# Four consecutive edges on a partition, streamed lists, and record loads issued by ScalarE

## The chip, the cores and the metric

The program runs on one core of a Trainium2 chip, as one launch. The metric is the device time of one execution in microseconds. The kernel before takes 4705.12 us in the median of three executions (4696.44 to 4706.55). The core has five engines that run their own instruction streams and meet at semaphores: TensorE (PE in the profile; its weight loads are PEld), VectorE (DVE), ScalarE (ACT), GpSimd (POOL) and SyncE (SP). DMAs are issued by SP and ACT (q1 and q10 in the profile, hardware queues) and by POOL (q0; all gathers and scatters by index).

## The reference

A graph of N = 100000 nodes with 64 channels and E = 25000 edges (`src`, `dst`, sorted by `dst`) passes through four layers, each of them `x = x + layer(h)`, `h = max(layernorm(x), 0)`:

```
L0: y = relu(A_hat h W3' + b3);  A_hat y W4' + b4       A_hat: normalised adjacency with self loops
L1: expm(-t L) h, four substeps of a Taylor series of 20 terms; one application is
        v <- scale * segment_sum(edge_w * v[dst], src)
L2: segment_sum, segment_max and segment_mean of edge_attr (E x 32) over src, u;  relu(. W1 + b1) W2 + b2
L3: segment_max over dst of relu([x_i, x_j - x_i] W' + b)
```

With 25000 edges over 100000 nodes most nodes have no edge at all; the kernel treats the nodes without an edge in bulk and those with one through the edges.

## The kernel before, in words

An edge array is cut into 50 chunks of CE = 500 edges, four edges for each of P = 125 partitions (U = 4). `chunk_rows` (L108) says which: edge u x 125 + p of a chunk lies on partition p, as its u-th of four. A row of 64 floats is 256 bytes, so a chunk is loaded or stored in 500 pieces. `fwd` (L221) turns a chunk by four TensorE transposes into [64, 500] with edges in order along the columns, so that running sums along a segment are scans on VectorE; `back` (L248) turns it back. Loops over chunks are written by `pipeline` (L191): each engine has a `turn(m, k)` in which it does its part of chunk k and of chunks ahead or behind; two buffers (b = k % 2) alternate. The order of the instructions is that of the code; nothing reorders them.

The stages in order of time: setup (constants, tables filled with zeros, histogram); the first convolution, with a counting sort of the edges by `src` beside it; the second convolution, which also writes each edge's record (8 header words, 32 attributes, 64 channels; `rec`, PAYW wide) to its sorted place, `sorted_edges`; a mask stage, which loads the record heads `recs` in sorted order (L1287) and derives masks and list positions; the first series term; lists; the Taylor tail; l2; a patch of the rows that have edges; the last layer. Beside the second convolution and the first term run the nodes without edges (`nodes`, tiles `n_*`).

Lists: from the second term on only few edges have a nonzero term. List k holds the records of the edges of term k. The list stage goes over it in pairs of tiles of UL x 125 records (UL = 4 for k=2, 2 for k=3 and 4, 1 for k=5); the number of pairs is known at run time only. For each pair SP loads records and their neighbours' owners (L1569); VectorE makes indices; POOL gathers the terms (L1579); VectorE multiplies; TensorE transposes; VectorE scans; POOL scatters the records of the next list (L1586), the new terms (L1593), and adds them into `series` (L1595).

l2 (from L1883): SP loads attributes, `series` and `base`; TensorE turns attributes and counts (L2009, L2010); VectorE scans sums and maxima (L1957, L1960) and means; TensorE multiplies (L2015, L2020) with ScalarE's relu (L1990) between; VectorE adds up; SP stores two tables and POOL scatters rows (L716).

Second convolution, SP and ScalarE: `load_rec` (L1127 to L1133) is called by SP's turn for chunk k + 1, once the record buffer's scatter has ended; ScalarE's `record` (L1218) copies the place index and the header words for chunk k + 1; POOL scatters the record when both are there.

## Time and profile before

| | |
|---|---|
| median of three executions | 4705.12 us |
| profiled execution | 4696.1 us |
| its span | 4694.3 us |
| TensorE busy | 2673.4 us (57%) |
| VectorE busy | 2899.6 us (62%) |
| ScalarE busy | 977.8 us (21%) |
| GpSimd busy | 3313.0 us (71%) |
| HBM read, written | 178.86 MB, 144.05 MB |

The profile is of one execution. Times are microseconds from the start of the span. "Busy" counts the instructions proper of an engine; an issue of a DMA by SP or ACT is not counted, an indirect DMA of POOL is, for as long as POOL makes its descriptors. "Idle before" is the time in which the engine did nothing ahead of an instruction, and what ended it; "issue" means that the profile shows nothing that it waited for. A share of a DMA queue is the time that its packets took, as a share of sixteen engines' time. Since the stages have different limits, the share over the whole span says little; the views below are of single stages.

### The profile page before, as it was taken

What the parts mean: (1) busy time and instruction counts of PE and PEld (TensorE: products, weight loads), DVE (VectorE), ACT (ScalarE), POOL (GpSimd) and SP (SyncE); (2) the same over time, 40 slices, a digit from 0 to 9 for tenths busy, and PEclk for the clock granted to TensorE, in tenths of its full rate; (3) what the DMA queues carried; (4) which work ended last, traced back from release to release, by engine and by line L of the source; (5) the groups of instructions that cost most, each with busy time, mean ns of one, the idle gap of its engine ahead of it and who ended that gap; (6) DMA issues with size and microseconds to landing.
All of it is one profiled execution on the core that took longest, in us unless ns stands there. A gap on an engine that the chain in (4) does not pass through costs nothing. (4 is left out here: it accounts for less than half of the span.)

```text
span 4694.3 us, 50586 instructions
## 1 busy us (share of the span) xinstructions
PE 2673.4 (57%) x9742; PEld 1674.3 (36%) x9742; DVE 2899.6 (62%) x6730; ACT 977.8 (21%) x2625; POOL 3313.0 (71%) x2584
## 2 busy tenths in 40 slices
PE   5725778777767676628888842211455550245554
PEld 3313444444445454425565532211333330022222
DVE  8965777777779999948999941111355540144443
ACT  0002222222223333314444410000000000022221
POOL 6777888888867777728888857765145558788887
PEclk9977888888865655555555555555555555555555
DMA  6112323332345555535555521111034432211211
GB/s 176 21 35 51 63 61 63 63 63 60 65 94 125 124 125 124 125 65 106 116 113 110 114 41 14 13 13 11 3 69 83 84 77 18 28 41 41 42 40 34
DMA packets 836344, 318.55 MB, mean 68 GB/s; under 512 B 762871, under 2 KB 779105, under 8 KB 836053
## 3 DMA queue, kind: packets, MB, share of 16 engines
q1 hardware_dynamic: 674489, 240.35, 22.4%
q0 software_dynamic: 157840, 61.28, 9.8%
q10 hardware_dynamic: 3978, 16.54, 1.2%
q14 instruction: 29, 0.24, 0.0%
q8 instruction: 8, 0.13, 0.0%
HBM read 178.86 MB, written 144.05 MB: 69 GB/s over the span
## 5 line engine op out<-in xcount | busy, mean ns | idle before, releaser
L716 POOL DMA_INDIRECT out_rows<-l_o,l_ixe x400 | 486.0, 1215 | 286.2 <-issue 285.9
L820 PE MATMUL banks<-place,sort_hiT 125*125 125x400 f32 x800 | 404.5, 639 | 56.7 <-DVE sort_hiT L772 53.1
L695 PEld LDWEIGHTS banks<-w_sb,n_z 128*125 128x125 f32 x1600 | 315.9, 305 | 137.9 <-issue 124.9
L709 POOL DMA_INDIRECT c_g<-qs_dst_by_edge,c_ixj x200 | 273.0, 1365 | 115.4 <-issue 115.4
L703 POOL DMA_INDIRECT t_g<-h_by_edge,t_ix x200 | 250.6, 1253 | 144.1 <-ACT t_ix L1484 88.3
L2238 PE MATMUL banks<-ident,l_h 125*64 125x125 f32 x400 | 92.4, 412 | 456.1 <-DVE l_h L219 456.1
L695 PE MATMUL banks<-w_sb,n_z 128*125 128x64 f32 x1600 | 333.9, 395 | 0.0
L358 POOL DMA_INDIRECT xq<-in_x,src_i x200 | 250.2, 1251 | 99.8 <-issue 99.8
L1110 POOL DMA_INDIRECT sorted_edges<-rec,c_ixp x200 | 261.8, 1309 | 61.5 <-issue 60.9
L716 POOL DMA_INDIRECT list<-lrec,t_list_at x200 | 257.2, 1286 | 61.0 <-issue 60.7
L703 POOL DMA_INDIRECT c_words<-node_words,c_ixd x200 | 253.4, 1267 | 61.0 <-issue 61.0
L703 POOL DMA_INDIRECT c_x<-in_x,c_ixd x200 | 250.2, 1251 | 65.0 <-issue 60.7
L703 POOL DMA_INDIRECT c_words<-node_words,c_ixs x200 | 252.4, 1262 | 61.0 <-issue 57.9
L703 POOL DMA_INDIRECT l_g<-x_by_run,l_ixs x200 | 244.1, 1220 | 65.5 <-issue 59.7
L1661 PE MATMUL banks<-ident,k_m 125*65 125x125 f32 x66 | 28.0, 424 | 451.4 <-DVE k_m L1625 451.4
L2238 PEld LDWEIGHTS banks<-ident,l_h 125*64 125x64 f32 x400 | 61.9, 167 | 544.9 <-issue 535.1
L798 DVE CUSTOM_DVE_ANT_1 sort_products<-sort_lo,banks,sort_occ 125x800 f32<-125x800 f16 x200 | 207.2, 1036 | 51.2 <-issue 39.9
L820 PEld LDWEIGHTS banks<-place,sort_hiT 125*125 125x125 f32 x800 | 167.5, 228 | 168.5 <-issue 63.3
L232 PE MATMUL banks<-ident,n_h 125*128 125x125 f32 x400 | 107.3, 423 | 206.3 <-DVE n_h L219 206.3
L404 PE MATMUL banks<-lo_hot,hi_hot 125*125 125x400 f16 x792 | 178.7, 349 | 76.8 <-DVE lo_hot L506 70.4
L239 PE MATMUL banks<-n_hT,w_sb 64*128 64x250 f32 x800 | 201.7, 654 | 36.4 <-ACT n_hT L665 36.4
L2149 DVE TENSOR_REDUCE l_sum<-l_g 125x8 f32<-125x512 f32 x50 | 34.3, 686 | 290.2 <-DMA l_g<-x_by_run,l_ixs 290.2
(380 smaller groups left out, 7309.2 us busy)
## 6 DMA issues: line engine op xcount, KB each, us to landing
n_x<-in_x SPq DMA_DIRECT2D x100, 224.0 KB
n_xb<-in_x SPq DMA_DIRECT2D x100, 224.0 KB
out_rows<-n_o SPq DMA_DIRECT2D x100, 224.0 KB
sort_src<-in_src_pad SPq DMA_DIRECT2D x50, 244.1 KB
sort_hi<-hi_by_edge SPq DMA_DIRECT2D x50, 244.1 KB
terms<-zeros ACTq DMA_DIRECT2D x2, 5943.4 KB
out_rows<-l_o,l_ixe POOLq DMA_INDIRECT x400, 3.9
terms<-t_tr SPq DMA_DIRECT2D x50, 127.0 KB
```

Source lines behind the costliest of these rows:

```text
L232: ins = pe.transpose(ps[0:2 * C, i * P:(i + 1) * P], X[:, 2 * i * C:(2 * i + 2) * C], ident[0:P, 0:P])
L239: ins = pe.matmul(ps[0:HID, odd, 0:CE // 2], w3_sb[odd * C:(odd + 1) * C, :], HT[odd * C:(odd + 1) * C, :], start=True, stop=True)
L358: pool.indirect_dma_start(out=XQ[:, t, :], out_offset=None, in_=x, in_offset=bass.IndirectOffsetOnAxis(ap=src_i[:, t:t + 1], axis=0)).then ...
L404: ins = pe.matmul(hist[2 * k + a][0:P, 0:HALF], hi_hot[k][b][:, :], lo_hot[k][b][:, a * HALF:(a + 1) * HALF], start=False, stop=False, ski ...
L695: ins = pe.matmul(bank[7][0:P, (h * U + u) * C:(h * U + u + 1) * C], self.Z[h][:, tile_at(u)], w4_sb[:, :], start=False, stop=h * U + u == ...
L703: pool.indirect_dma_start(out=rows_sb[:, u * f:(u + 1) * f], out_offset=None, in_=table, in_offset=bass.IndirectOffsetOnAxis(ap=ix[:, u:u ...
L709: pool.indirect_dma_start(out=rows_sb[:, u * f:(u + 1) * f], out_offset=None, in_=table, in_offset=bass.IndirectOffsetOnAxis(ap=ix[:, u:u ...
L716: pool.indirect_dma_start(out=table, out_offset=bass.IndirectOffsetOnAxis(ap=ix[:, u:u + 1], axis=0), in_=rows_sb[:, u * f:(u + 1) * f], i ...
L798: dve.tensor_tensor_reduce(out=self.ttj[:, :, :], in0=self.lo_hot[i][:, :].rearrange("p (a c) -> p a c", a=2), in1=self.sel[0:P, :, 0:HALF ...
L820: ins = pe.matmul(self.sel[0:P, a, 0:HALF], self.hiT[b][:, i * P:(i + 1) * P], place[:, a * HALF:(a + 1) * HALF], start=True, stop=True)
L1110: pool.indirect_dma_start(out=pay, out_offset=bass.IndirectOffsetOnAxis(ap=ixp[b][:, u:u + 1], axis=0), in_=rec[b][:, u * PAYW:(u + 1) * P ...
L2238: ins = pe.transpose(bank[4 * a + i][0:C, u * P:(u + 1) * P], rU(H[a])[:, i * U + u, :], ident[0:P, 0:P])
```

## The change

1. A chunk's edge 4 x p + u lies on partition p. The four rows of a partition are one piece of 1 KB. Transposes, weights and columns that belong to lane u are reached with a stride of four words (`lane`, `by_lane`).
2. The record holds its attributes twice (PAYW 136). Its loads, two of `attr` and one of `x1_own`, are issued by ScalarE in `record` and not by SP.
3. A fourth table `terms[3]` takes the terms of k=2; they are not added into `series` there. l2 loads this table and adds it.
4. The lists: POOL gathers the next tile ahead of the scatters of the current one; VectorE makes the next tile's indices ahead of the current tile's work; the list record is copied into a tile of its own.
5. l2's attributes are loaded by ScalarE, 65 columns in one DMA, two chunks ahead.
6. The load of the record heads is cut into eight; list positions are counted on 50 columns.

```
-PAYW = HEAD + ATTR + C
+PAYW = HEAD + 2 * ATTR + C
-    chunk_rows = lambda a, c: a[bass.ds(c * CE, CE), :].rearrange("(u p) f -> p u f", p=P)
+    chunk_rows = lambda a, c: a[bass.ds(c * CE, CE), :].rearrange("(p u) f -> p u f", u=U)
+    lane = lambda a, u: a.rearrange("f (p u) -> f u p", u=U)[:, u, :]
+    by_lane = lambda a: a.rearrange("p (c u) -> p u c", u=U)
...  # fwd, back
-                ins = pe.transpose(ps[0:f, u * P:(u + 1) * P], X[:, u, 0:f], ident[0:P, 0:P])
+                ins = pe.transpose(lane(ps[0:f, 0:CE], u), X[:, u, 0:f], ident[0:P, 0:P])
-                ins = pe.transpose(ps[0:P, u * f:(u + 1) * f], S[0:f, u * P:(u + 1) * P], ident[0:f, 0:f])
+                ins = pe.transpose(ps[0:P, u * f:(u + 1) * f], lane(S[0:f, :], u), ident[0:f, 0:f])
...  # setup, ScalarE
-                    for table in (terms[0], terms[2]):
+                    for table in (terms[0], terms[2], terms[3]):
...  # counting sort, VectorE
-                dve.scalar_tensor_tensor(out=self.eq[:, 0:(i + 1) * P], in0=self.src_b[b][:, 0:(i + 1) * P], scalar=self.khl_c[:, i, 0:1],
-                                         in1=earlier[:, (U - 1 - i) * P:], op0=ALU.is_equal, op1=ALU.mult, accum_out=self.occ[:, i:i + 1]).then_inc(self.hot_r, 1)
+                dve.scalar_tensor_tensor(out=r3(self.eq)[:, 0:i + 1, :], in0=by_lane(self.src_b[b][:, :])[:, 0:i + 1, :], scalar=self.khl_c[:, i, 0:1],
+                                         in1=r3(earlier)[:, U - 1 - i:, :], op0=ALU.is_equal, op1=ALU.mult, accum_out=self.occ[:, i:i + 1]).then_inc(self.hot_r, 1)
...  # second convolution: POOL, SP, ScalarE
-                            pool.wait_ge(rec_in[b], q * 32 + 32)
+                            pool.wait_ge(rec_in[b], q * 48 + 48)
-                            sp.dma_start(r3(rec[b])[:, :, HEAD:HEAD + ATTR], chunk_rows(attr, 2 * m + k)).then_inc(rec_in[b], 16)
-                            sp.dma_start(r3(rec[b])[:, :, HEAD + ATTR:], chunk_rows(x1_own, 2 * m + k)).then_inc(rec_in[b], 16)
-                        load_rec(m, k + 1)
                                 act.wait_ge(sent[b], (m + k // 2) * (16 * U))
+                            for at in (HEAD, HEAD + ATTR):
+                                act.dma_start(r3(rec[b])[:, :, at:at + ATTR], chunk_rows(attr, 2 * m + k)).then_inc(rec_in[b], 16)
+                            act.dma_start(r3(rec[b])[:, :, HEAD + 2 * ATTR:], chunk_rows(x1_own, 2 * m + k)).then_inc(rec_in[b], 16)
                             act.activation(ixp[b][:, :], pos_f[:, cols], ACT.Copy)
...  # mask stage, SP
-                    sp.dma_start(recs[:, :, :], pay[:, 0:RCNT].rearrange("(t p) a -> p t a", p=P)).then_inc(recs_in, 16)
+                    for u in range(U):
+                        for part in PARTS:
+                            sp.dma_start(recs[:, :, :].rearrange("p (c u) a -> p u c a", u=U)[part, u, :, :],
+                                         pay[:, 0:RCNT].rearrange("(c p u) a -> p u c a", p=P, u=U)[part, u, :, :]).then_inc(recs_in, 16)
...  # lists
-                tin, tout = terms[1 if k == 2 else 2 * (k % 2)], terms[2 * ((k + 1) % 2)]
+                tin, tout = terms[(1, 3, 0, 2)[k - 2]], terms[(3, 0, 2, 0)[k - 2]]
+                ADDED = k > 2
+                                if ADDED:
                                     pool.indirect_dma_start(out=series, out_offset=at, in_=TR[b][:, u * TW:u * TW + C], in_offset=None,
                                                             compute_op=ALU.add).then_inc(sent[b], 16)
+                        gathers(0, 0)
+                        with pool.Fori(0, pairs_of(pool)) as j:
+                            gathers(1, j)
+                            scatters(0, j)
+                            gathers(0, j + 1)
+                            scatters(1, j)
+                        indices(0, 0, 0)
                         with dve.Fori(0, pairs_of(dve)) as j:
+                            indices(j * 2 + 1, 1, j)
+                            main(j * 2, 0, j)
+                            indices(j * 2 + 2, 0, j + 1)
+                            main(j * 2 + 1, 1, j)
...  # l2: SP, VectorE, ScalarE
-                            sp.dma_start(r3(AR[b])[:, :, 0:1 + ATTR], chunk_rows(pay, c)[:, :, RCNT:HEAD + ATTR]).then_inc(a_in[b], 16)
-                            sp.dma_start(r3(AR[b])[:, :, 1 + ATTR:], chunk_rows(pay, c)[:, :, HEAD:HEAD + ATTR]).then_inc(a_in[b], 16)
+                            sp.dma_start(r3(D2[b]), chunk_rows(terms[3], c)[:, :, 0:C]).then_inc(d_in[b], 16)
+                            ch.link(dve.tensor_tensor(out=H[b][:, :], in0=D[b][:, :], in1=D2[b][:, :], op=ALU.add))
+                            act.dma_start(r3(AR[b]), chunk_rows(pay, c)[:, :, RCNT:HEAD + 2 * ATTR]).then_inc(a_in[b], 16)
```

Three places show how the instructions stand. The first is POOL's loop over the pairs of tiles of list k=2; `k_g` are gathered terms, `list` the next list, `k_tr` the new terms. Before:

```order
L1579 DMA k_g<-terms,k_gix 125x65 x8
L1586 DMA list<-k_rec,k_lix 26125x4 x4
L1593 DMA terms<-k_tr,k_tix 26125x65
L1595 DMA series_by_place<-k_tr,k_tix 26125x64
L1593 DMA terms<-k_tr,k_tix 26125x65
L1595 DMA series_by_place<-k_tr,k_tix 26125x64
L1593 DMA terms<-k_tr,k_tix 26125x65
L1595 DMA series_by_place<-k_tr,k_tix 26125x64
L1593 DMA terms<-k_tr,k_tix 26125x65
L1595 DMA series_by_place<-k_tr,k_tix 26125x64
L1586 DMA list<-k_rec,k_lix 26125x4 x4
```

and the same loop on POOL after the change, with the gathers of the first tile ahead of it:

```order
L1583 DMA k_g<-terms,k_gix 125x65 x4
L1579 REGISTER_ALU
L1583 DMA k_g<-terms,k_gix 125x65 x4
L1591 DMA list<-k_next_rec,k_lix 26125x4 x4
L1598 DMA terms<-k_tr,k_tix 26125x65 x4
```

Eight gathers stood ahead of all scatters of a pair; now four stand ahead of the other tile's scatters, and the additions into `series_by_place` are gone from this list.

The second is ScalarE in the second convolution; `n_std` and `n_hT` belong to the node tiles, `c_ixj` and `c_ixp` are index copies, `rec` is the record. Before:

```order
L215 ACTIVATE n_std<-n_var,eps 125x8
L1216 ACTIVATE c_ixj<-head 125x4
L1224 ACTIVATE c_ixp<-pos_f 125x4
L1225 ACTIVATE rec<-head 125x4x8
L665 ACTIVATE n_hT<-banks 128x500
```

and the same place on ScalarE after the change:

```order
L217 ACTIVATE n_std<-n_var,eps 125x8
L1208 ACTIVATE c_ixj<-head 125x4
L1217 DMA rec<-in_edge_attr 125x4x32 x2
L1218 DMA rec<-x_own_by_edge 125x4x64
L1219 ACTIVATE c_ixp<-pos_f 125x4
L1220 ACTIVATE rec<-head 125x4x8
L666 ACTIVATE n_hT<-banks 128x500
```

Three DMA issues now stand between the copy of the gather index and the two copies for the record, and with them ahead of `n_hT`.

The third is ScalarE's loop over the chunks in l2; `l_z` is the relu, `l_ixe` the scatter index. Before:

```order
L1990 ACTIVATE l_z<-banks,b1u 128x500
L1993 ACTIVATE l_ixe<-srcS_end 125x4
```

and after:

```order
L2018 DMA l_attr<-sorted_edges 125x4x65
L2028 ACTIVATE l_z<-banks,b1u 128x500
L2030 REGISTER_ALU
L2031 ISA
L2031 ACTIVATE l_ixe<-srcS_end 125x4
```

The attribute load of the chunk after next stands ahead of the relu of the current chunk.

## Rows read from the trace of the kernel before

**Rows 1.** windows by stage: busy us (instructions) per engine, granted clock, DMA share, GB/s
```profile
357.00:1315.00 958.00, 740.65 (x2773) 424.02 (x2774) 718.08 (x1890) 269.99 (x747) 756.01 (x600) 0.83 0.30 61
1315.00:2030.00 715.00, 484.94 (x1933) 343.74 (x1932) 635.62 (x1258) 244.03 (x601) 534.89 (x400) 0.55 0.51 120
2030.00:2095.00 65.00, 3.11 (x8) 1.92 (x8) 16.05 (x42) 2.19 (x14) 0.26 (x1) 0.50 0.40 51
...
2745.00:3313.00 568.00, 101.17 (x462) 97.06 (x462) 82.81 (x429) 10.55 (x22) 371.56 (x264) 0.50 0.16 13
...
3418.00:3868.00 450.00, 258.07 (x900) 159.49 (x900) 243.20 (x353) 38.66 (x100) 238.21 (x200) 0.56 0.40 82
```

**Rows 2.** groups of POOL in k=2 (2749 to 3130): busy us, mean ns | idle before
```profile
L1595 POOL DMA_INDIRECT series_by_place<-k_tr,k_tix x48 | 96.0, 2000 | 14.6 <-issue 14.6
...
L1593 POOL DMA_INDIRECT terms<-k_tr,k_tix x48 | 57.5, 1198 | 15.5 <-issue 15.1 <-DVE k_tix L1620 0.3
```

**Rows 3.** POOL's timeline, one pair of tiles of k=2: start, us, ..., [idle before]
```profile
3000.66 1.24 POOL L1579 DMA_INDIRECT k_g<-terms,k_gix  x1 [0.30 <-issue]
...
3008.85 1.22 POOL L1579 DMA_INDIRECT k_g<-terms,k_gix  x1 [2.40 <-DVE k_tix L1620]
...
3019.93 1.22 POOL L1586 DMA_INDIRECT list<-k_rec,k_lix  x1 [5.32 <-issue]
...
3062.68 1.25 POOL L1579 DMA_INDIRECT k_g<-terms,k_gix  x1 [0.30 <-issue]
```

**Rows 4.** POOL's timeline: first gathers of k=2, 3, 4, first list scatters
```profile
2756.03 1.24 POOL L1579 DMA_INDIRECT k_g<-terms,k_gix  x1 [31.77 <-issue]
...
2773.20 1.22 POOL L1586 DMA_INDIRECT list<-k_rec,k_lix  x1 [5.33 <-issue]
...
3136.13 1.25 POOL L1579 DMA_INDIRECT k_g<-terms,k_gix  x1 [10.40 <-DVE k_tix L1620]
...
3146.78 1.22 POOL L1586 DMA_INDIRECT list<-k_rec,k_lix  x1 [4.86 <-issue]
...
3251.27 1.25 POOL L1579 DMA_INDIRECT k_g<-terms,k_gix  x1 [10.35 <-issue]
```

**Rows 5.** waits in l2 (3418 to 3868): us in total, times, longest
```profile
DVE l_in L1957 <- PE banks L2010: 158.4, 50, 6.7
...
PE banks L2009 <- DMA l_attr<-sorted_edges: 148.6, 49, 9.8
```

**Rows 6.** DMA queues: l2 3500-3800, last layer 4100-4600, fills 20-45, record heads 2040-2071
```profile
q1 hardware_dynamic: 103903, 22.06, 35.6%
...
q1 hardware_dynamic: 40400, 10.24, 9.0%
...
q10 hardware_dynamic: 1119, 5.46, 69.4%
...
q1 hardware_dynamic: 24943, 0.70, 49.5%
```

**Rows 7.** waits in the mask stage (2030 to 2095)
```profile
DVE gi_i L1303 <- DMA recs<-sorted_edges: 36.5, 1, 36.5
```

**Rows 8.** groups of VectorE in the mask stage: strided and dense operand
```profile
L1310 DVE TENSOR_TENSOR tmp_m<-tmp_m,head 125x200 f32<-125x200 f32 x1 | 0.5, 515 | 0.0
...
L1339 DVE TENSOR_TENSOR tmp_m<-tmp_m,actv 125x200 f32<-125x200 f32 x1 | 0.4, 368 | 0.0
```

**Rows 9.** waits in the first (357-1315) and second convolution (1315-2030)
```profile
DVE c_x L960 <- ACT c_q_own L1017: 72.8, 46, 7.3
...
ACT n_hT L665 <- PE banks L232: 168.5, 50, 5.2
```

**Rows 10.** issues of the sync queue by line: duration ns min/median/max
```profile
L1133 SPq DMA_DIRECT2D rec<-x_own_by_edge x50: 484/1564/2099, 1327.7 to 1997.8; - x50
...
L905 SPq DMA_DIRECT2D q_own_by_edge<-c_q_own x50: 264/3778/4397, 405.6 to 1316.0; - x50
```

**Rows 11.** groups of TensorE in l2: one kind of transposes
```profile
L2010 PE MATMUL banks<-ident,l_attr 125*32 125x125 f32 x200 | 83.0, 415 | 0.0
```

More of the change, by code:

```diff
@@ L383, in _ @@
                     ins.then_inc(head_ready, 1)
-                    act.wait_ge(filled, 16 * (2 * 2 + 4 + len(lists)))
+                    act.wait_ge(filled, 16 * (2 * 3 + 4 + len(lists)))
                 @block.tensor
@@ L819, in select @@
                 for a in range(2):
-                    ins = pe.matmul(self.sel[0:P, a, 0:HALF], self.hiT[b][:, i * P:(i + 1) * P], place[:, a * HALF:(a + 1) * HALF],
+                    ins = pe.matmul(self.sel[0:P, a, 0:HALF], lane(self.hiT[b][:, :], i), place[:, a * HALF:(a + 1) * HALF],
                                     start=True, stop=True)
@@ L1554, in gnn @@
                 fits, pairs_f = sb(nm + "fits", [1, T // 2]), sb(nm + "pairs_f", [1, 1])
-                rows_in, ix_r, got, m_r, mT, mk_r, s_r, l_r, s_back, t_r, sent = (sems(nm + n) for n in (
-                    "rows_in", "indices", "gathered", "messages", "mT", "maskT", "scanned", "list_rows", "back", "rows", "sent"))
-                dl, z_r = sem(nm + "link"), sem(nm + "zero")
-                SENT = 16 * UL * 3
+                rows_in, ix_r, rec_used, got, m_r, mT, mk_r, s_r, l_r, s_back, t_r, l_sent, sent = (sems(nm + n) for n in (
+                    "rows_in", "indices", "rec_used", "gathered", "messages", "mT", "maskT", "scanned", "list_rows", "back", "rows", "list_sent", "sent"))
+                pl, dl, z_r = sem(nm + "indices_link"), sem(nm + "link"), sem(nm + "zero")
+                ADDED = k > 2
+                SENT = 16 * UL * (2 if ADDED else 1)
                 g3 = lambda a: a[:, :].rearrange("p (u f) -> p u f", u=UL)
@@ new lines, in gathers @@
+                        def gathers(b, n):
+                            pool.wait_ge(ix_r[b], n + 1)
+                            pool.wait_ge(m_r[b], n)
+                            pool.sem_inc(pool_went_on, 1)
+                            for u in range(UL):
+                                pool.indirect_dma_start(out=G[b][:, u * TW:(u + 1) * TW], out_offset=None, in_=tin,
+                                                        in_offset=bass.IndirectOffsetOnAxis(ap=gix[b][:, u:u + 1], axis=0))\
+                                    .then_inc(got[b], 16)
@@ new lines, in scatters @@
+                        def scatters(b, n):
+                            pool.wait_ge(l_r[b], n + 1)
+                            pool.sem_inc(pool_went_on, 1)
+                            for u in range(UL):
+                                pool.indirect_dma_start(out=lout, out_offset=bass.IndirectOffsetOnAxis(ap=lix[b][:, u:u + 1], axis=0),
+                                                        in_=L[b][:, u, :], in_offset=None,
+                                                        bounds_check=E, oob_is_err=False).then_inc(l_sent[b], 16)
+                            pool.wait_ge(t_r[b], n + 1)
+                            pool.sem_inc(pool_went_on, 1)
+                            for u in range(UL):
+                                at = bass.IndirectOffsetOnAxis(ap=tix[b][:, u:u + 1], axis=0)
+                                pool.indirect_dma_start(out=tout, out_offset=at, in_=TR[b][:, u * TW:(u + 1) * TW],
+                                                        in_offset=None).then_inc(sent[b], 16)
+                                if ADDED:
@@ L1671, in _ @@
                                 ins.then_inc(mT[b], 1)
-                            for b in range(2):
                                 pe.wait_ge(s_r[b], j + 1)
@@ L1788, in _ @@
                             if first == 2:
-                                sp.dma_start(DEL[:, :, :], edge_rows(terms[1])).then_inc(first_in, 16)
-                                sp.wait_ge(first_in, 16)
+                                for u in range(U):
+                                    sp.dma_start(lane_sums(u), lane_rows(terms[1], u)).then_inc(first_in, 16)
+                                sp.wait_ge(first_in, 16 * U)
                             def step(i, par):
@@ L1810, in _ @@
                     def _(sp):
-                        sp.dma_start(edge_rows(series), DEL[:, :, :]).then_inc(series_out, 16)
-                        sp.wait_ge(series_out, 16)
+                        for u in range(U):
+                            sp.dma_start(lane_rows(series, u), lane_sums(u)).then_inc(series_out, 16)
+                        sp.dma_start(terms[3][0:E, :].rearrange("(p c) f -> p (c f)", p=P).rearrange("p (k z) -> p k z", z=2 * P),
+                                     zero_rows[:, 0:2 * P].unsqueeze(1).to_broadcast([P, T * TW // (2 * P), 2 * P])).then_inc(series_out, 16)
+                        sp.wait_ge(series_out, 16 * U + 16)
         with nc.Else():
@@ L1884, in gnn @@
             sb, sem, sems = alloc(s2)
-            B0, H, O, D = ([sb(f"l2_{n}{b}", [P, U * C]) for b in range(2)] for n in ("base", "delta", "o", "series"))
+            B0, H, O, D, D2 = ([sb(f"l2_{n}{b}", [P, U * C]) for b in range(2)] for n in ("base", "delta", "o", "series", "second"))
             ixe = [sb(f"l2_ixe{b}", [P, U], i32) for b in range(2)]
```

230 lines of the change are left out of this document (108 added, 122 removed).

## The prediction

> **What bounds the kernel now.** The span of the profiled execution is 4694.3 us and the execution took 4696.1 us, 9 us under the median of 4705.12 us; the sum below is made against 4696.1 us and stands for the median as well, since the difference is about the 0.2% (9 us) that a measurement of this kernel can tell from no change.
>
> I read the stages first, because the engine that limits changes from stage to stage. In [rows 1] one sees the first convolution (357 to 1315 us) with 600 POOL gathers, the second (1315 to 2030) with VectorE busy 636 of 715 us, the mask stage of 65 us in which nothing is busy for long, the list stage (2745 to 3313) in which only POOL works, and the edge-attribute layer l2 (3418 to 3868) in which no engine reaches 60%. What is not listed there (setup, the first series term, the Taylor tail, the patch, the last layer) has no limiting instruction changed.
>
> Second, the lists. In the first list, k=2, POOL's groups [rows 2] hold 48 accumulates into the series at 2.00 us and 48 scatters of terms at 1.20 us. The timeline [rows 3] has the two waits of one pair of tiles and the start of the next pair: the pair starts at 3000.66 and the next at 3062.68, 62.0 us, of which 2.40 and 5.32 us are idle where ordinary issue costs 0.30. The first gathers and scatters [rows 4] give the lengths: k=2 takes from 2756.03 to 3136.13, 380.1 us, with its first list scatter 17.2 us after its first gather; k=3 takes until 3251.27, 115.1 us.
>
> Third, l2. The waits [rows 5] show TensorE waiting 148.6 us for the attribute rows and VectorE 158.4 us for the transposes behind them: a DMA limits here. The view of the DMA queues [rows 6] shows the sync queue's packets: in 300 us of l2 103903 packets took 35.6% of sixteen engines, 5.7 packets in flight on average and 16.4 ns each (0.356 x 16 x 300 / 103903). A chunk moves 3000 of them (six DMAs of 500 pieces), so it takes 3000 x 300 / 103903 = 8.66 us.
>
> **The change part by part.**
>
> *Lists.* The series accumulate leaves k=2: 48 x (2.00 + 0.30) = 110 us of POOL, the engine that alone works there. The second part is the new order: gathers of the next tile stand ahead of the scatters of the current one. In [rows 3] a tile's last gather ends at about 3006.5 and its first list scatter starts at 3019.93, 13.5 us later at most as the price of the VectorE and TensorE work. In the new order a tile's gathers are followed by the other tile's scatters (4 x 1.51 + 4 x 1.50 = 12.0 us) and its gathers (6.1), 18.1 us, so the 13.5 are covered and the idle 2.10 + 5.02 = 7.1 us per pair goes. The new pair is 24 x 1.513 = 36.3 us against 62.0. k=2 then: 17.2 to the first list scatter, as before, then 12.1 + 6.05 + 12.1 = 30.3 for the rest of the first pair, five pairs at 36.3 = 181.5, and the 10.4 us turnover that the first gather of k=3 shows ([rows 4]): 239.4 against 380.1, so -141. k=3 keeps its accumulates: 10.65 to its first scatter ([rows 4]), then 24.3 for the rest of the first pair, 2 x 27.35 for the others and 10.4 of turnover: 100 against 115.1, -15. Each of k=4 and k=5 has one pair, nothing to overlap, and one additional tile of gathers (2 x 1.5 and 1 x 1.5 us): +5. Lists: -151. Bounds: -165 if the first pairs profit too, -108 if the 7.1 us of the six pairs of k=2 stay.
>
> *l2.* A chunk's 3000 packets become 500 of 260 bytes (attributes, one DMA by ScalarE two chunks ahead), 500 of 256 bytes (the second term) and 4 x 125 of 1 KB. The queues [rows 6] price 256 bytes at 17.8 ns (last layer) and 4.9 KB at 248 ns (fills). No row has 1 KB; the line from 28 bytes (9.8 ns) through 256 gives 45 ns, the line from 256 to 4.9 KB gives 56, I take 50, between two ends that lie close. So 1000 x 17.8 + 500 x 50 = 42.8 us of packet time against 3000 x 16.4 = 49.2. At the same 5.7 in flight 7.5 us a chunk, 58 us less over the stage. I take 7.75 us, -45, because the engines, busy for 5.2 (TensorE) and 4.9 us (VectorE) a chunk by [rows 1], are no longer far away and their latencies don't overlap fully. Bounds: the engines' pace of about 6.5 us, which POOL's four scatters nearly need (238.2 / 200 = 1.19 us each and 0.30 between them, 6.0 us), gives -105; VectorE's additional add lies beside the DMAs; if packets of 1 KB cost 63 ns, nothing is gained, and with more queueing +10.
>
> *Mask stage.* VectorE waits 36.5 us for the record heads [rows 7], 25000 packets of 28 bytes in 31 us at half of the sixteen engines. The load is cut into eight, four of 112 and four of 13 partitions. The fills, cut into the same partitions, held 69.4% of sixteen engines on their queue with others beside it [rows 6]; at that share 31 us become 31 x 0.495 / 0.694 = 22, at all sixteen engines 15. I take -14, between the two and nearer to the second, since nothing else moves there; bounds 0 and -22. Eight issues of about 0.3 us in place of one lie beside it.
>
> *First convolution.* POOL's 600 gathers at 1.26 + 0.30 = 936 of 958 us set the pace. VectorE's one-hot compares now read the sources with a stride of 16 bytes, 1250 elements a chunk (125 + 250 + 375 + 500). The nearest rows [rows 8] are the same operation with one operand at 32 bytes of stride, 515 against 368 ns for 200 elements, 0.74 ns an element: 0.92 us a chunk. VectorE's wait for ScalarE (72.8 us in [rows 9], 1.5 a chunk) takes that up. I take +5; if that cover is gone, 50 x 0.92 = +46; if the larger stores ease POOL's DMAs, -10.
>
> *Second convolution.* The sync queue loses two issues a chunk, ScalarE gets three, between its index copies and its next activation. ScalarE waits 168.5 us, 3.4 a chunk, at that place for TensorE [rows 9]; these waits hide them. The sync queue's own issue of the same load takes 0.48 to 2.10 us, 1.56 in the median [rows 10]; between three short and three median ones I expect 2 to 3 us, within the 3.4. I take 0. Bounds: three at 1.56 are 4.7, 1.3 beyond the cover, +65; -10 if the sync queue's other loads come sooner. Behind the loads on ScalarE stand the place index, the head copy and the activation of the node tiles; TensorE's products wait for the last, POOL's record scatter for the others and now for 48 in place of 32 increments.
>
> *The rest.* Filling a fourth term table lies beside the gathers of the setup (+1). The transposes with a column stride of 16 bytes in the first term, the second convolution and the last layer stand where VectorE or POOL limits: 0. The count on 50 in place of 200 columns is below 1 us.
>
> Sum: -151 - 45 - 14 + 5 + 0 + 1 = -204; 4696.1 - 204 = 4492 us.
>
> **Rivals.**
>
> *A. The transposes become slow.* TensorE now writes PSUM with a stride of four words. No row of before has such a write, so nothing in it speaks for a cost; that TensorE in [rows 5] waits for DMA speaks for cover. In l2 the transposes of one kind hold TensorE for 83.0 us [rows 11], those of the other kind as long; at double that TensorE's 5.2 us a chunk become 8.5, the stage keeps its 8.65 and the 45 us of l2 are lost: 4537 us. The Trainium skill, "Advanced Engine Details and Errata", section "Memory Cachelines", says that any non-contiguous pattern in PSUM significantly slows matmuls; no run here shows it so far.
>
> *B. l2 doesn't profit.* Packets of 1 KB at 63 ns, or latency in place of throughput: 4537 us as well. Against it speak the packets' queueing in [rows 6].
>
> *C. The lists stay in step.* If VectorE, which now works tile by tile, takes longer than the 18.1 us between a tile's gathers and its scatters, the 7.1 us per pair stay: 6 x 7.1 = 43 us, 4535. For it speaks that the tile's chain now holds the other tile back; against it that 13.5 us in [rows 3] include waiting for POOL.
>
> *D. Slower: ScalarE becomes the bound of the second convolution.* Where the sync queue issues stores of that shape in a row, one takes 3.78 us [rows 10]. Three of that are 11.3 us a chunk; less the 3.4 that [rows 9] cover, 7.9 x 50 = +397, in all 4492 + 397 = 4889 us. The change is slower than before once the three take over 7.5 us a chunk ((204 / 50) + 3.4). Against it: those are stores behind stores on one queue, and ScalarE's queue carries nothing else there.
>
> *E. The change doesn't do what it says*: the accumulates of k=2 go in any case, since they are no longer issued, so the gain can't be under about 110 - 46 = 64 us unless D holds.
>
> **How the numbers follow.** Forecast 0.62; A 0.14; B 0.09; C 0.08; D 0.05; several small losses together that use up the lists' gain 0.02. The likeliest is 4492. The terms' bounds go down to -165 - 105 - 22 = -292 (less 20), and up to -108 + 10 + 46 + 65 = +13; these ends don't come together, so I take 4410 to 4585 for eight in ten, which holds A, B, C, and the second convolution's +65 or the first's +46 with one of them. Faster (by over 9 us) 0.94: all but D and part of the small losses; same 0.02; slower 0.04.
>
> **What would show it.** In the profile after: no accumulate group in the k=2 window, a pair of tiles at 36 to 37 us with issue gaps of 0.30 throughout, k=2 about 240 us from first gather to k=3's first; l2's chunk at 7.5 to 8 us and its wait for attribute rows under 100 us; the wait for record heads near 20 us; the second convolution still 715 us, VectorE busy some 640 of it, and ScalarE's wait for TensorE shortened by what the loads take. A is seen in the duration and distance of the transposes, C in idle of 2 us or more ahead of the list scatters, D in a second convolution over 800 us with TensorE and VectorE waiting for ScalarE. The prediction is wrong if the lists gain under 110 us, or if a stage that I cost at nothing moves by over 30.

## The result and the profile after

The changed kernel takes 4492.55 us in the median of four executions (4484.91 to 4499.09), the kernel before in the same comparison 4703.05 us; the ratio is 0.9553 with a 95% interval of 0.9532 to 0.9574. The forecast was 4492 us. The forecast met the median within a microsecond, but its terms were off by up to 32 us and mostly made up for each other. The profiled execution took 4499.09 us, its span is 4497.4 us against 4694.3.

First the span as a whole: busy time, share and count of each engine, from the page of the kernel after.

```profile
PE 2786.3 (62%) x9756; PEld 1828.6 (41%) x9756; DVE 2978.1 (66%) x6823; ACT 982.4 (22%) x2625; POOL 3258.0 (72%) x2545
```

The engines are busier in sum than before (TensorE by 113 us, VectorE by 78 us) in a kernel that is 4.5% faster. Only the stages tell why. These are the stages of the kernel after that answer to [rows 1], between the first instructions that belong to each: window, length, busy time (instructions) of TensorE, its weight loads, VectorE, ScalarE and POOL, granted clock, DMA share, GB/s.

```profile
361.90:1362.10 1000.20, 837.09 (x2803) 556.16 (x2801) 771.95 (x1900) 270.02 (x744) 790.59 (x600) 0.81 0.27 59
1362.10:2076.80 714.70, 472.70 (x1900) 336.40 (x1900) 635.58 (x1252) 243.81 (x600) 534.49 (x400) 0.55 0.50 129
2076.80:2120.60 43.80, 3.26 (x12) 2.40 (x12) 11.60 (x34) 1.19 (x12) 0.00 (x0) 0.50 0.77 62
2776.50:3013.40 236.90, 73.58 (x336) 70.99 (x336) 50.50 (x241) 6.98 (x12) 178.47 (x149) 0.50 0.16 15
3280.00:3677.20 397.20, 277.73 (x900) 178.92 (x900) 264.52 (x403) 43.67 (x100) 237.92 (x200) 0.56 0.40 109
```

The first convolution has grown, with more busy time on VectorE (772 us) and POOL (791 us for the same 600 gathers); the second is what it was; the mask stage, k=2 and l2 have shrunk. Measured between the same pairs of instructions in both traces:

| stage | before | after | difference | forecast |
|---|---|---|---|---|
| setup, up to the first gather of the first convolution | 361.0 | 361.9 | +0.9 | +1 |
| first convolution, up to the first load of the second | 963.7 | 1000.2 | +36.5 | +5 |
| second convolution, up to the load of the record heads | 714.1 | 714.7 | +0.6 | 0 |
| mask stage, up to the first gather of the first term | 55.9 | 43.8 | -12.1 | -14 |
| first term, up to the first gather of k=2 | 661.3 | 655.9 | -5.4 | 0 |
| lists, up to the Taylor tail | 561.2 | 401.9 | -159.3 | -151 |
| Taylor tail | 102.3 | 101.6 | -0.7 | 0 |
| l2, up to the patch | 453.6 | 397.2 | -56.4 | -45 |
| patch and last layer | 821.2 | 820.2 | -1.0 | 0 |
| sum | 4694.3 | 4497.4 | -196.9 | -204 |

**Lists.** POOL's timeline in k=2, one pair of tiles from first gather to first gather (start, duration, engine, line, tile, idle before), answers to [rows 3]:

```profile
2950.70 1.23 POOL L1583 DMA_INDIRECT k_g<-terms,k_gix  x1 [0.30 <-issue]
...
2956.80 1.23 POOL L1591 DMA_INDIRECT list<-k_next_rec,k_lix  x1 [0.31 <-issue]
...
2962.86 1.19 POOL L1598 DMA_INDIRECT terms<-k_tr,k_tix  x1 [0.30 <-issue]
...
2968.82 1.23 POOL L1583 DMA_INDIRECT k_g<-terms,k_gix  x1 [0.30 <-issue]
...
2974.91 1.23 POOL L1591 DMA_INDIRECT list<-k_next_rec,k_lix  x1 [0.30 <-issue]
...
2986.92 1.23 POOL L1583 DMA_INDIRECT k_g<-terms,k_gix  x1 [0.30 <-issue]
```

The pair takes 2986.92 - 2950.70 = 36.2 us (forecast 36.3) and idles 0.30 us everywhere. The first gathers of k=2, 3 and 4 answer to [rows 4]:

```profile
2776.49 1.23 POOL L1583 DMA_INDIRECT k_g<-terms,k_gix  x1 [30.66 <-issue]
...
3013.37 1.23 POOL L1583 DMA_INDIRECT k_g<-terms,k_gix  x1 [8.64 <-issue]
...
3111.87 1.24 POOL L1583 DMA_INDIRECT k_g<-terms,k_gix  x1 [8.71 <-issue]
```

k=2 takes 236.9 us against 380.1 (forecast 239.4), k=3 98.5 against 115.1 (forecast 100). The idle time ahead of the first gathers of k=3 and k=4 is 8.6 and 8.7 us in place of 10.4 and 10.3. From the first gather of k=4 to the Taylor tail 66.5 us pass against 66.0, where I had added 5 for the surplus tiles of k=4 and k=5: shorter turnovers and waits pay for these.

**l2.** The waits (in total, times, longest) and, from 3350 to 3630 us, the DMA queues of the kernel after answer to [rows 5] and the first row of [rows 6]:

```profile
DVE l_delta L1999 <- DMA x_by_run<-l_o: 90.9, 47, 4.2
...
PE banks L2046 <- DMA l_attr<-sorted_edges: 70.1, 45, 13.1
...
DVE l_in L1984 <- PE banks L2047: 12.0, 6, 7.3
```

```profile
q1 hardware_dynamic: 38027, 23.71, 26.7%
q10 hardware_dynamic: 18706, 4.82, 7.9%
```

TensorE's wait for attributes has halved (148.6 to 70.1), VectorE's for the transposes has gone from 158.4 to 12.0, and a new one has come, for a store's end (90.9). The two queues hold 34.6% of sixteen engines, 5.5 packets in flight against 5.7 before: the DMA still limits, as the fourth experiment shows, and has less to do. 37 chunks pass in these 280 us, so a chunk takes 7.6 us.

**Mask stage.** The wait that answers to [rows 7]:

```profile
DVE gi_i L1301 <- DMA recs<-sorted_edges: 23.0, 1, 23.0
```

23.0 us in place of 36.5.

### The profile page after: what moved, and what is told of

Its sections match the earlier page's. It is cut to its first block and busy times, and to the rows that moved or that the text cites. A ratio compares the mean times of both kernels' runs of the same rounds, so it can differ in the third digit from the quotient of the medians.

```text
span 4497.4 us, 51000 instructions
## 1 busy us (share of the span) xinstructions
PE 2786.3 (62%) x9756; PEld 1828.6 (41%) x9756; DVE 2978.1 (66%) x6823; ACT 982.4 (22%) x2625; POOL 3258.0 (72%) x2545
## 3 DMA queue, kind: packets, MB, share of 16 engines
q0 software_dynamic: 141504, 63.14, 10.3%
## 5 line engine op out<-in xcount | busy, mean ns | idle before, releaser
L821 PE MATMUL banks<-place,sort_hiT 125*125 125x400 f32 x800 | 437.8, 683 | 29.9 <-DVE sort_hiT L773 29.2
L704 POOL DMA_INDIRECT c_words<-node_words,c_ixd x200 | 268.2, 1341 | 61.0 <-issue 61.0
L704 POOL DMA_INDIRECT c_x<-in_x,c_ixd x200 | 260.3, 1301 | 65.3 <-issue 60.7
L704 POOL DMA_INDIRECT c_words<-node_words,c_ixs x200 | 262.1, 1310 | 61.0 <-issue 58.8
L717 POOL DMA_INDIRECT list<-lrec,t_list_at x200 | 252.5, 1262 | 61.0 <-issue 61.0
L821 PEld LDWEIGHTS banks<-place,sort_hiT 125*125 125x125 f32 x800 | 232.8, 315 | 118.1 <-issue 106.4
L241 PE MATMUL banks<-n_hT,w_sb 64*128 64x250 f32 x800 | 201.9, 655 | 37.9 <-ACT n_hT L666 37.7
L254 PE MATMUL banks<-ident,c_s 64*125 64x64 f32 x400 | 112.8, 419 | 153.2 <-DVE c_s L1171 77.1
```

The lines of the kernel that those rows point to most:

```text
L241: ins = pe.matmul(ps[0:HID, odd, 0:CE // 2], w3_sb[odd * C:(odd + 1) * C, :], HT[odd * C:(odd + 1) * C, :], start=True, stop=True)
L254: ins = pe.transpose(ps[0:P, u * f:(u + 1) * f], lane(S[0:f, :], u), ident[0:f, 0:f])
L704: pool.indirect_dma_start(out=rows_sb[:, u * f:(u + 1) * f], out_offset=None, in_=table, in_offset=bass.IndirectOffsetOnAxis(ap=ix[:, u:u ...
L717: pool.indirect_dma_start(out=table, out_offset=bass.IndirectOffsetOnAxis(ap=ix[:, u:u + 1], axis=0), in_=rows_sb[:, u * f:(u + 1) * f], i ...
L821: ins = pe.matmul(self.sel[0:P, a, 0:HALF], lane(self.hiT[b][:, :], i), place[:, a * HALF:(a + 1) * HALF], start=True, stop=True)
```

## The experiments

Eight kernels ran. They ask, in this order: what made the first convolution slower; what bounds l2; how the lists' gain is divided; and what the move of the record loads to ScalarE was worth. Each but the last was timed in one execution; executions of one kernel lie up to 21 us apart here, so it is the stages that are compared and not the totals.

What there was to explain in the first convolution: POOL's time is 600 gathers and the gaps between them. The gaps are as before (182.6 and 182.9 us), the gathers went from 756.0 to 790.6 us in sum. So 34.6 of the 36.5 us are a longer mean gather, 1.260 to 1.318 us. Three things in the stage have changed shape: VectorE's compares read with a stride of 16 bytes, TensorE's weight loads do, and the stores go in pieces of 1 KB. The compare of the kernel before and after, of all four lengths of 125 to 500 elements (min/median/max in ns):

```profile
L786 DVE SCALAR_TENSOR_TENSOR sort_eq<-sort_src,sort_khl,earlier x200: 331/546/734, 388.4 to 1316.8; 125x125 f32<-125x125 int32 x50, 125x375 f32<-125x375 int32 x50
```

```profile
L787 DVE SCALAR_TENSOR_TENSOR sort_eq<-sort_src,sort_khl,earlier x200: 418/766/1127, 389.3 to 1354.2; 125x125 f32<-125x125 int32 x50, 125x375 f32<-125x375 int32 x50
```

**Dense compares** (`e1_dense_compare`)

```
+                    dve.tensor_copy(src_turn[:, :].rearrange("r (u p) -> r p u", u=U), src_row[:, :].rearrange("r (p u) -> r p u", u=U)).then_inc(hi_r, 1)
...
+                    sp.dma_start(tile_rows(src_lanes), src_turn[:, :]).then_inc(stored, 16)
...
-                sp.dma_start(self.src_b[b][:, :], src_pad[bass.ds(c * CE + 1, CE)].partition_broadcast(P))
+                sp.dma_start(self.src_b[b][:, :], src_lanes[bass.ds(c * CE, CE)].partition_broadcast(P))
...
-                dve.scalar_tensor_tensor(out=r3(self.eq)[:, 0:i + 1, :], in0=by_lane(self.src_b[b][:, :])[:, 0:i + 1, :], scalar=self.khl_c[:, i, 0:1],
+                dve.scalar_tensor_tensor(out=r3(self.eq)[:, 0:i + 1, :], in0=r3(self.src_b[b])[:, 0:i + 1, :], scalar=self.khl_c[:, i, 0:1],
```

> The changed kernel, with the sources for the counting sort's compares written once, in the setup, in the order of the lanes, so that VectorE reads them dense again. All else is as in the changed kernel. Theory 1 (VectorE's reads with a stride of 16 bytes slow POOL's gathers in the first convolution): the four compares fall from 428, 661, 881 and 1106 ns to 340, 471, 599 and 728 ns, POOL's 600 gathers from a mean of 1.32 to 1.26 us, and the stage (first gather to the second convolution's first load) from 1000 to 964 to 970 us. Theory 2 (TensorE's weight loads with a stride of 16 bytes do it): the compares fall likewise, the gathers stay at 1.31 to 1.32 us and the stage at 995 to 1000 us. Theory 3 (the stores in pieces of 1 KB do it): as theory 2.

POOL's three groups of gathers in the first convolution of this kernel (busy us, mean ns | idle before):

```profile
L708 POOL DMA_INDIRECT c_words<-node_words,c_ixd x200 | 255.4, 1277 | 61.0 <-issue 61.0
L708 POOL DMA_INDIRECT c_x<-in_x,c_ixd x200 | 251.8, 1259 | 67.2 <-issue 62.8 <-ACT c_ixd L992 4.4
L708 POOL DMA_INDIRECT c_words<-node_words,c_ixs x200 | 250.1, 1251 | 61.0 <-issue 58.5 <-DVE c_xc L209 1.2 <-DMA x_dst_by_edge<-c_x 1.2
```

and the same groups of the changed kernel:

```profile
L704 POOL DMA_INDIRECT c_words<-node_words,c_ixd x200 | 268.2, 1341 | 61.0 <-issue 61.0
L704 POOL DMA_INDIRECT c_words<-node_words,c_ixs x200 | 262.1, 1310 | 61.0 <-issue 58.8 <-DMA x_dst_by_edge<-c_x 1.5 <-DVE c_xc L208 0.6
L704 POOL DMA_INDIRECT c_x<-in_x,c_ixd x200 | 260.3, 1301 | 65.3 <-issue 60.7 <-ACT c_ixd L988 4.7
```

The gathers are back at 757.3 us in sum (1.262 us), the stage takes 971.8 us, the execution 4470.23. Theory 1 holds: while VectorE reads with a stride, POOL's gathers take longer. Theories 2 and 3 fall for the bulk, since this kernel keeps the strided weight loads and the stores of 1 KB. The times of the single instructions place the excess as well: in the changed kernel 212 of the 600 gathers run in part beside a compare and take 1.454 us in the mean, the other 388 take 1.243; before, 195 took 1.312 and 405 took 1.235. The stage stays 8 us above that of before: 4.6 of these come after the last gather (29.7 us to the next stage against 25.1), 2.2 are gaps between gathers and 1.3 the gathers. Between kernels that are equal in this stage it differs by 3 us either way.

**Dense weights** (`e2_dense_weights`)

```
-                        ins = pe.transpose(lane(bank[7][0:CHUNKS, 0:CE], u), by_lane(hi[0][:, :])[:, u, :], ident[0:P, 0:P])
+                        ins = pe.transpose(bank[7][0:CHUNKS, u * P:(u + 1) * P], by_lane(hi[0][:, :])[:, u, :], ident[0:P, 0:P])
...
-                    ins = pe.matmul(self.sel[0:P, a, 0:HALF], lane(self.hiT[b][:, :], i), place[:, a * HALF:(a + 1) * HALF],
+                    ins = pe.matmul(self.sel[0:P, a, 0:HALF], self.hiT[b][:, i * P:(i + 1) * P], place[:, a * HALF:(a + 1) * HALF],
```

> The changed kernel, with the high key words for the counting sort written in the order of the lanes, so that TensorE loads its selection weights dense again; VectorE's compares keep their stride. Theory 1 (VectorE's strided reads slow POOL): weight loads fall from 315 to about 230 ns, POOL's gathers stay at 1.31 to 1.32 us and the first convolution at 995 to 1000 us. Theory 2 (TensorE's strided weight loads slow POOL): gathers at 1.26 to 1.28 us and the stage at 964 to 975 us. Theory 3 (stores of 1 KB): nothing moves but the weight loads.

POOL's three groups in the stage:

```profile
L704 POOL DMA_INDIRECT c_words<-node_words,c_ixd x200 | 265.4, 1327 | 61.0 <-issue 61.0
L704 POOL DMA_INDIRECT c_words<-node_words,c_ixs x200 | 261.3, 1306 | 61.0 <-issue 59.1 <-DMA x_dst_by_edge<-c_x 1.5 <-DVE c_xc L208 0.3
L704 POOL DMA_INDIRECT c_x<-in_x,c_ixd x200 | 254.6, 1273 | 65.6 <-issue 61.3 <-ACT c_ixd L988 4.3
```

The selection's weight loads fall from a mean of 315 ns to 242. The stage takes 996.0 us, the gathers 781.3 in sum and 1.302 in the mean; the execution 4497.34. Five kernels with strided compares and unchanged weights (the changed one and those of the fourth to the seventh experiment) show 996.2 to 1002.2 us for this stage, and gathers of 785.4 to 791.1 us in sum, so that this kernel lies at or just under their lower end. Theory 2 falls for the bulk of the effect; a few microseconds may be the weights'.

**Dense compares, and more of them** (`e9_longer_dense`)

The edits of the first experiment, and in VectorE's turn:

```
+                if i == U - 1:
...
+                    dve.scalar_tensor_tensor(out=self.more[:, :], in0=self.src_b[b][:, :], scalar=self.khl_c[:, i, 0:1],
+                                             in1=earlier[:, :], op0=ALU.is_equal, op1=ALU.mult, accum_out=self.more_occ[:, :])
```

> The changed kernel with dense compares, and one more dense compare of 500 elements a chunk into a tile that nobody reads, so that VectorE works about 0.81 us longer a chunk, nearly as long as with the strided compares (0.92). Theory 1a (it is the stride that slows POOL's gathers): gathers stay at 1.26 to 1.27 us and the first convolution at 970 to 977 us. Theory 1b (it is VectorE's longer work, whatever its reads): gathers at 1.30 to 1.32 us and the stage at 993 to 1003 us.

POOL's three groups in the stage:

```profile
L708 POOL DMA_INDIRECT c_words<-node_words,c_ixd x200 | 260.7, 1303 | 61.0 <-issue 61.0
L708 POOL DMA_INDIRECT c_words<-node_words,c_ixs x200 | 253.8, 1269 | 61.0 <-issue 58.9 <-DMA x_dst_by_edge<-c_x 1.5 <-DVE c_xc L209 0.6
L708 POOL DMA_INDIRECT c_x<-in_x,c_ixd x200 | 246.0, 1230 | 69.2 <-issue 64.5 <-ACT c_ixd L998 4.7
```

The additional compare takes 0.727 us and 0.080 for its sum, POOL's gathers 760.4 us in sum and 1.267 in the mean, the stage 978.3 us, the execution 4478.53 (the Taylor tail, which the edit doesn't touch, took 7 us more than in the first experiment). VectorE's longer work alone adds 3 of the 33 us that the strided compares add to the gathers: it is the stride (theory 1a). Why a strided read of VectorE lengthens a gather of POOL, the runs don't show; that stays open.

**l2 on more DMA engines** (`e4_l2_all_engines`)

```
+                            for part in PARTS:
-                            sp.dma_start(r3(D[b]), chunk_rows(series, c)).then_inc(d_in[b], 16)
+                                sp.dma_start(r3(D[b])[part], chunk_rows(series, c)[part]).then_inc(d_in[b], 16)
...
```

The other four DMAs of the sync queue and the attribute load are cut likewise, and the waits count twice as many.

> The changed kernel, with each load and store of l2 cut into one DMA of 112 partitions and one of 13, as the fills and the record heads are. The bytes and packets are the same, the sync queue issues ten DMAs a chunk in place of five, ScalarE two in place of one. Theory (l2 is bound by few DMA engines, 5.5 packets in flight of 16): packets in flight may rise above 7, the chunk falls from 7.6 us to the engines' pace of 6.3 to 6.8 us, and the stage from 397 to 335 to 360 us. Rival (bound by what the memory gives at 114 GB/s, or by the issues of the sync queue): packets take longer than 46 and 18 ns or the queue's issues grow, and the stage stays at 385 to 420 us.

The stage (in a window that starts 2.7 us ahead of it), and the DMA queues within it, from 3325 to 3560 us:

```profile
3275.30:3608.00 332.70, 268.11 (x900) 173.53 (x900) 269.06 (x403) 43.90 (x100) 243.04 (x200) 0.58 0.54 130
```

```profile
q1 hardware_dynamic: 42405, 23.74, 37.1%
q10 hardware_dynamic: 19923, 4.91, 11.7%
```

l2 takes 332.7 us against 397.2, the execution 4432.27. The queues now hold 48.8% of sixteen engines, 7.8 packets in flight, at 137 in place of 114 GB/s: neither the memory nor the issues of the sync queue were the limit, but the way in which transfers of 125 partitions use the DMA engines. The packets of the trace, POOL's included, say more than their mean: in the changed kernel fewer than five are in flight for less than 0.1% of the 280 us, as if five engines never rested; in this kernel none is in flight for 13% of the 235 us. The Trainium skill, "DMA: Bandwidth & Descriptors", section "Why a DMA increments its semaphore by 16 and not by 1", states that a DMA runs on the largest number of engines up to 16 that divides the slowest dimension of both its sides; by this rule an estimate is 5 for 125 partitions and 16 for 112. The five packets that are nearly always in flight agree with it. The means don't count engines: the record heads, a load of 125 partitions too, had 7.9 packets in flight in [rows 6]. The edit also doubles the number of DMAs; a cut that does this and keeps the number of engines was not run.

TensorE's chain is next: its waits for attributes are down to a single one of 9.9 us at the start, and of the 235 us it works 204 and waits 28 for its own relu. POOL's four scatters, 6.1 us a chunk with the 0.30 between them, are nearly as long. A chunk takes 6.2 us, counted as the 7.6 above (37.7 chunks in 235 us).

**Lists in step** (`e7_lists_in_step`)

```
-                        gathers(0, 0)
                         with pool.Fori(0, pairs_of(pool)) as j:
+                            gathers(0, j)
                             gathers(1, j)
                             scatters(0, j)
-                            gathers(0, j + 1)
                             scatters(1, j)
```

> The changed kernel, with POOL's order in the lists as before (both tiles gathered, then both tiles scattered); the accumulates of k=2 stay out. Theory (the stream hides 7.1 us of waiting per pair): a pair of k=2 takes 36.3 + 7.1 = 43.4 us and less the gathers that the loop no longer makes ahead, k=2 from its first gather to that of k=3 about 237 - 6 + 5 x 7.1 = 266 us; k=3 10 to 15 us longer, less 3. Rival (the waits were there only because VectorE worked in step as well): the pair stays at 36 to 38 us, k=2 at 231 to 240 us.

Two list scatters, one pair apart, in POOL's timeline of this kernel:

```profile
2911.60 1.21 POOL L1583 DMA_INDIRECT k_g<-terms,k_gix  x1 [0.30 <-issue]
2918.02 1.23 POOL L1591 DMA_INDIRECT list<-k_next_rec,k_lix  x1 [5.21 <-issue]
...
2959.11 1.23 POOL L1591 DMA_INDIRECT list<-k_next_rec,k_lix  x1 [5.28 <-issue]
```

A pair takes 41.1 us, with one wait of 5.2; k=2 takes 254.3 us, the execution 4519.29. Neither number was met: the stream of POOL hides 4.9 us per pair, not 7.1. The other wait, 2.40 us ahead of the second tile's gathers in [rows 3], is gone here too. Two parts of the change can have removed it, and no run tells them apart: VectorE now makes the second tile's indices ahead of the first tile's work, and the sync queue now loads a tile's records once the indices of the tile before it in that buffer are made and its record is copied, and no longer waits for its scatters.

**Accumulates of k=2 put back** (`e6_accumulate_k2`; the second term is counted twice)

```
-                ADDED = k > 2
+                ADDED = True
```

> The changed kernel, with the accumulates of k=2 put back behind the terms' scatters (the second term is then counted twice, since l2 still adds its table). Theory (POOL alone sets the pace, and 48 accumulates cost 2.30 us each): k=2 from 237 to 237 + 110 = 347 us, a pair 36.2 + 18.4 = 54.6 us without waits. Rival (the accumulates' time was partly hidden by waits that the stream has removed, or their writes now collide with the gathers): a pair over 57 us or under 52.

A pair goes from 2863.54 to 2918.51 in its timeline:

```profile
2863.54 1.25 POOL L1583 DMA_INDIRECT k_g<-terms,k_gix  x1 [0.30 <-issue]
...
2877.40 2.01 POOL L1601 DMA_INDIRECT series_by_place<-k_tr,k_tix  x1 [0.30 <-issue]
...
2918.51 1.25 POOL L1583 DMA_INDIRECT k_g<-terms,k_gix  x1 [0.31 <-issue]
```

55.0 us without waits, k=2 348.8 us, the execution 4602.19: 111.9 us for 48 accumulates, 2.33 us each. Of the 143 us that k=2 gained, 112 are the accumulates and 17 POOL's order (254.3 - 236.9). The remaining 14 stand in waits of the kernel before that the kernel with the lists in step doesn't have either: 9.4 us ahead of the second tile's gathers (1.7 to 2.1 us above the ordinary 0.30, in five of the six pairs), 2.1 in the turnover to k=3, and about 2.5 ahead of scatters.

**Record loads back on the sync queue** (`e5_records_by_sync`)

```
-                            for at in (HEAD, HEAD + ATTR):
-                                act.dma_start(r3(rec[b])[:, :, at:at + ATTR], chunk_rows(attr, 2 * m + k)).then_inc(rec_in[b], 16)
-                            act.dma_start(r3(rec[b])[:, :, HEAD + 2 * ATTR:], chunk_rows(x1_own, 2 * m + k)).then_inc(rec_in[b], 16)
+                            for at in (HEAD, HEAD + ATTR):
+                                sp.dma_start(r3(rec[b])[:, :, at:at + ATTR], chunk_rows(attr, 2 * m + k)).then_inc(rec_in[b], 16)
+                            sp.dma_start(r3(rec[b])[:, :, HEAD + 2 * ATTR:], chunk_rows(x1_own, 2 * m + k)).then_inc(rec_in[b], 16)
...
+                        load_rec(m, k + 1)
```

> The changed kernel, with the three record loads of the second convolution issued by the sync queue, a chunk ahead, at the place of before. Theory (VectorE sets the pace, the loads are hidden on either queue): the second convolution stays at 712 to 717 us against 714.7, ScalarE's wait at the place of the loads goes from 3.3 us of issue back to 3.4 us of waiting for TensorE. Rival (the change of the queue freed the sync queue, whose other loads then came sooner): 720 to 740 us.

ScalarE's wait in this kernel, and its wait and POOL's in the changed one (second convolution of each):

```profile
ACT n_hT L666 <- PE banks L234: 168.7, 50, 5.2
```

```profile
ACT c_ixp L1219 <- issue: 163.7, 50, 4.8
...
L1111 POOL DMA_INDIRECT sorted_edges<-rec,c_ixp x200 | 260.4, 1302 | 69.1 <-issue 60.0 <-DMA rec<-x_own_by_edge 8.3 <-ACT rec L1220 0.6
```

The second convolution takes 713.1 us against 714.7, the execution 4492.4. In the changed kernel ScalarE spends 163.7 us, 3.3 a chunk, on the three issues; without them it waits 168.7 us at the next activation, the 3.4 a chunk of [rows 9]. POOL waits for the moved loads, 8.3 us in two waits ahead of its record scatters and 7.3 us in 24 ahead of its gathers, and the stage is no longer for it. The move is worth nothing either way.

**Dense sort and split l2 together** (`e8_dense_and_split`): the edits of the first, second and fourth experiment in one kernel.

> The changed kernel with three edits: dense compares, dense selection weights in the counting sort, and l2's loads and stores cut into 112 and 13 partitions. If the gains add up: first convolution 1000 to about 966 us (28 from the compares, 4 to 6 from the weights), l2 397 to 333 us, in all 4492 - 34 - 64 = 4394 us, ratio to the kernel before 0.934. If POOL's gathers are at their undisturbed 1.26 us with dense compares already, the weights add nothing: 4400 us.

4400.68 us in the median of five (4399.44 to 4403.01), a ratio of 0.9362 to the kernel before, interval 0.9347 to 0.9377, below that of the changed kernel. The first convolution takes 972.7 us, l2 332.9. With dense compares the dense weights add nothing that shows: 972.7 against 971.8. This version beats both kernels.

## Why the prediction was right, and where it was wrong

**The lists**: right in mechanism and size. POOL alone sets the pace, an instruction costs its duration and 0.30 us, and 24 of them make the pair: 36.2 us against 36.3. The division was off: the stream on POOL hid 4.9 and not 7.1 us per pair; the other wait went with the lists' other changes (VectorE's order, the earlier record loads). The surplus gathers were counted; the turnovers, 1.6 to 2.4 us shorter each, were not, and the lists gained 8 us more than forecast.

**l2**: the mechanism was right, the size too small by 11 us. Packets of 1 KB were taken at 50 ns between 45 and 56 and took 46, which is near enough: the 50 make 7.5 us a chunk at 5.7 in flight, and the chunk takes 7.6. I had put 7.75 in the sum, on the ground that the engines were near; the fourth experiment shows them at 6.2 us a chunk, further away than that and a little under the lower bound given (6.5).

**Mask stage**: 13.5 us off the wait and 12.1 off the stage against 14. That the size came right is luck in part. The eight issues were put at about 0.3 us each and took 0.35 to 4.14, together 16.7 us of the 19.5 from the first issue to VectorE's start (32.9 before). And the packets were put at the 9.8 ns of before on sixteen engines at most one each; from 2081 to 2100 us their queue held 112% of sixteen engines, 17.9 packets in flight, at 18.2 ns a packet (1.12 x 16 x 19 us / 18731).

**The first convolution**: the step failed that said "POOL's 600 gathers at 1.26 + 0.30 = 936 of 958 us set the pace" and kept the 1.26 for the kernel after. The gathers do set the pace, but they became 1.318 while VectorE read with a stride, 34.6 us in all. What the prediction worked out instead, VectorE's own time, was priced well (0.92 us a chunk; VectorE's busy time in the stage grew by 50 us), and most of it is taken up as it said: the experiment with more dense work adds 0.81 us a chunk, 40 us in all, and moves the stage by 6.5. The measured +36.5 lies within the +46 that I gave as the bound for another reason.

**The second convolution, first term, tail, patch, last layer**: no stage costed at nothing moved by more than 5.4 us. That is the first term, in which POOL's 200 list scatters take 252.5 us in place of 257.2; the cause stays open.

**The rivals.** A, slow transposes, did not come. In the first convolution, and in l2, the transposes into columns of stride four take what the dense ones took (min/median/max in ns, before and after; the l2 group of [rows 11] is 82.6 us after, 83.0 before):

```profile
L225 PE MATMUL banks<-ident,c_h x200: 270/270/415, 382.3 to 1305.5; 125*64 125x125 f32 x100
```

```profile
L227 PE MATMUL banks<-ident,c_h x200: 270/270/415, 383.0 to 1341.8; 125*64 125x125 f32 x100
```

The Trainium skill, "Advanced Engine Details and Errata", section "Memory Cachelines", says that any non-contiguous pattern in PSUM significantly slows matmuls; here the measurement decides: a transpose of 125 x 64 took 270 ns in the median both ways. What that section says of SBUF, that accesses which go to another line of 16 bytes each time are penalised, agrees with the compares (1106 in place of 728 ns for 500 elements) and with the weight loads at the higher clock below. What did become slow on TensorE are those weight loads and the products behind them: its busy time in the first convolution grew from 745.6 to 837.1 us, which cost little there, since the first experiment keeps these strides and has the stage at 971.8 us. B did not come either, the gain of l2 being there. C came for none of the pairs after a list's first: VectorE's work for a tile fits. D did not come: three issues take 3.3 us a chunk, as long as the wait that hides them, and not the 7.5 from which they would have cost the gain. That left little room; the wait that the loads fill is the reason that the stage didn't move (with the loads back on the sync queue ScalarE waits 168.7 us at the next activation), not the shortness of the issues.

The forecast's agreement is better than its steps, and that it met the median within a microsecond is luck. In the profiled executions the change is -196.9 us against -204: +31.5 in the first convolution and +1.9 in the mask stage were met by -8.3 in the lists, -11.4 in l2, -5.4 in the first term and -1.2 elsewhere. So the sum missed by 7 us, and the profiled execution of after lies 7 us above its own median, which cancels the miss. Between the medians the change is -210.5 us.

## What to carry to other kernels

A layout that makes DMAs contiguous moves the stride to the engines: ask of each reader that gets it whether its read is on the path, and of each engine that sets a pace beside it whether that engine's duration will stay what it was. Where a table is read in strides again and again, write it once in the order of its reader. And where a DMA limits, look at the packets in flight before its bytes: transfers of 125 partitions kept 5.5 in flight and hardly ever fewer than five, the same bytes in 112 and 13 went through in 333 in place of 397 us, until TensorE's own chain was as long.

## What the runs showed of the hardware that was not expected

POOL's indirect DMAs depend on how VectorE reads: in the first convolution they take 1.318 us in the mean with compares of 16-byte stride beside them, 1.262 with dense ones, 1.267 with dense ones of nearly the same total duration.

A weight load with a stride of 16 bytes does not follow the granted clock. The same load of 128 x 125 numbers before (dense) and after (strided), min/median/max in ns:

```profile
L1066 PEld LDWEIGHTS banks<-w_sb,c_z_own x400: 183/189/336, 400.1 to 1315.2; 128*125 128x125 f32 x134
```

```profile
L1067 PEld LDWEIGHTS banks<-w_sb,c_z_own x400: 302/325/332, 401.3 to 1352.4; 128*125 128x125 f32 x134
```

Dense, its median is 189 ns in the stage, whose granted clock is 0.83, that is mostly the higher of the two levels (2.4 GHz), and it takes 336 at most; strided, 302 to 332 throughout at a granted clock of 0.81. In l2, at a granted clock of 0.56 in both kernels, mostly the lower level (1.2 GHz), the same load has a median of 331 ns dense (183 to 336) and 325 strided (302 to 327): at the lower level the stride costs nothing that shows.
